# Three tiles of every 32 groups fetched row by row by SyncE and ScalarE, in both passes of a graph layer

## The diff under test

In each pass, of every 32 groups (8 turns, a body), three lend one of their four gathers: place 15 and place 31, fetched row by row by SyncE, and place 30, fetched row by row by ScalarE, which spreads its 128 rows over 28 steps between its own work (four rows a step, eight in every seventh). ScalarE copies all three tiles into the gather buffers. In pass 2 SyncE issues 8 rows in each group's step beside the edge features, which are now loaded two groups at a time. Where a body is incomplete some places don't lend: 35 of 403 groups do in each pass. The dummy group is gone. The loops of ScalarE and VectorE in pass 2 and of GpSimd in both now hold 8 turns. The statistics of the first 95 strips are aggregated during the last turns of pass 1, and those of the rest are merged with them afterwards.

```diff
+BODY = 8
+SPAN = BODY * R
+PLACES = {15: 0, 31: 1, 30: 2}
+BODIES = TURNS // BODY
+NUMBERED = (BODIES * 16, BODIES * 16, (BODIES - 1) * 16)
+SPLICED = ((BODIES + 1) * BODY, BODIES * BODY, BODIES * BODY)
+SUPPLIERS = 3
...
-        side = sb("side", [P, D])
-        side_row = sb("side_row", [1, P], I32)
...
+        lone = msg[:, :, :, :].rearrange("p b j c -> p (b j c)")
+        side = lone[:, 0:3 * D].rearrange("p (n c) -> p n c", n=3)
+        side_row = lone[0:1, 3 * D:3 * D + 3 * P].rearrange("p (n c) -> p n c", n=3).bitcast(I32)
+        side2 = scanE[:, :, :, :].rearrange("p b j c -> p (b j c)")[:, 0:6 * D].rearrange("p (n c) -> p n c", n=3)
+        side_row2 = keepC[0:1, :, :].rearrange("p b e -> p (b e)")[:, 0:6 * P].rearrange("p (n c) -> p n c", n=3).bitcast(I32)
...
+        def lent1(i, r):
+
+            which = PLACES.get((i * R + r) % SPAN if isinstance(i, int) else r % SPAN, -1)
+            g = i * R + r if isinstance(i, int) else SPAN
+            lends = which >= 0 and (g >= SPAN or which == 1) and (g < BODIES * SPAN or which == 0)
+            return which if lends else -1
+
+        def lent2(i, r):
+
+            which = PLACES.get((i * R + r) % SPAN if isinstance(i, int) else r % SPAN, -1)
+            g = i * R + r if isinstance(i, int) else 0
+            lends = which >= 0 and 0 <= g < BODIES * SPAN and (g < T0 // BODY * SPAN or which < 2)
+            return which if lends else -1
+
+        def body_turn(i, r):
+
+            return (i + r // R) // BODY * BODY if isinstance(i, int) else i + r // SPAN * BODY
+
+        def fetch_number(eng, row, which, group, done):
+            with nc.allow_non_contiguous_dma(reason="a column of 128 indices becomes a row"):
+                eng.dma_start(row[:, which, :], src_m[:, bass.ds(group * J + (J - 1), 1)].rearrange("p a -> a p")
+                              ).then_inc(done[which], 16)
+
+        def fetch_rows(eng, kind, row, which, p0, p1, table, to, done):
+            for p in range(p0, p1, 4):
+                _, four = nc.values_load_multi_w_load_instructions(
+                    row[0:1, which, p:p + 4], engines=[kind], min_val=0, max_val=N - 1,
+                    skip_runtime_bounds_check_because="a source node's number is below N, as the gathers take it too")
+                for n, node in enumerate(four):
+                    eng.dma_start(to[p + n:p + n + 1, which, :], table[bass.ds(node, 1), :]).then_inc(done[which], 16)
...
-            with sp.Fori(1, SIDES) as n:
-                with nc.allow_non_contiguous_dma(reason="a column of 128 indices becomes a row"):
-                    sp.dma_start(side_row[:, :], src_m[:, bass.ds(n * (SG * J) + (SG * J - 1), 1)].rearrange("p a -> a p")
-                                 ).then_inc(s_siderow, 16)
-                sp.wait_ge(s_spliced, n * SUPER)
+                    sp.dma_start(gb[:, n:n + 1], v.rearrange("(c a) -> c a", a=1)).then_inc(s_wb, 16)
+
+            SP = mybir.EngineType.SP
+            fetch_number(sp, side_row, 1, SPAN - 1, s_number)
+            sp.wait_ge(s_number[1], 16)
+            fetch_number(sp, side_row, 0, SPAN + (SPAN // 2 - 1), s_number)
+            fetch_rows(sp, SP, side_row, 1, 0, P, x, side, s_fetched)
+            with sp.Fori(1, BODIES) as n:
+                fetch_number(sp, side_row, 1, n * SPAN + (SPAN - 1), s_number)
+                sp.wait_ge(s_number[0], n * 16)
                 sp.sem_inc(s_tick, 1)
-                sp.wait_ge(s_siderow, n * 16)
+                sp.wait_ge(s_spliced[0], n * BODY)
                 sp.sem_inc(s_tick, 1)
-                for p in range(0, P, 4):
-                    _, four = nc.values_load_multi_w_load_instructions(
-                        side_row[0:1, p:p + 4], engines=[mybir.EngineType.SP], min_val=0, max_val=N - 1,
-                        skip_runtime_bounds_check_because="a source node's number is below N, as the gathers take it too")
-                    for k, node in enumerate(four):
-                        sp.dma_start(side[p + k:p + k + 1, :], x[bass.ds(node, 1), :]).then_inc(s_siderows, 16)
-                sp.wait_ge(s_siderows, n * (16 * P))
-                sp.sem_inc(s_side, SUPER)
+                fetch_rows(sp, SP, side_row, 0, 0, P, x, side, s_fetched)
+                fetch_number(sp, side_row, 0, n * SPAN + (SPAN + SPAN // 2 - 1), s_number)
+                sp.wait_ge(s_number[1], n * 16 + 16)
+                sp.sem_inc(s_tick, 1)
+                sp.wait_ge(s_spliced[1], n * BODY)
+                sp.sem_inc(s_tick, 1)
+                fetch_rows(sp, SP, side_row, 1, 0, P, x, side, s_fetched)
+            sp.wait_ge(s_number[0], BODIES * 16)
+            sp.wait_ge(s_spliced[0], BODIES * BODY)
+            fetch_rows(sp, SP, side_row, 0, 0, P, x, side, s_fetched)
...
-            def load_group(i, r):
-                sp.dma_start(ea[:, r, :, :].rearrange("p j c -> p (j c)"),
-                             ea_v[:, bass.ds(i * R + r, 1), :].rearrange("p g c -> p (g c)")).then_inc(s_ea[r], 16)
+            def load_pair(i, r):
+                sp.dma_start(ea[:, r % R:r % R + 2, :, :].rearrange("p g j c -> p g (j c)"),
+                             ea_v[:, bass.ds(i * R + r, 2), :]).then_inc(s_ea[r % R // 2], 16)
...
+            def body(i, steps):
+                for k in steps:
+                    if k % 2 == 0 and not (isinstance(i, int) and i * R + k < R):
+                        sp.wait_ge(s_T, freed(i, k + 1, R))
+                        load_pair(i, k)
+                    which, part = k // (SPAN // 2), k % (SPAN // 2)
+                    if part == 0:
+                        if isinstance(i, int):
+                            sp.wait_ge(s_number[which], i * 2 + (NUMBERED[which] + 16))
+                            sp.wait_ge(s_spliced[which], i + SPLICED[which])
+                        else:
+                            sp.wait_ge(s_number[which], i * 2 + (NUMBERED[which] + 16))
+                            sp.sem_inc(s_tick, 1)
+                            sp.wait_ge(s_spliced[which], i + SPLICED[which])
+                            sp.sem_inc(s_tick, 1)
+                        if which == 1 and not (isinstance(i, int) and i + BODY >= BODIES * BODY):
+                            fetch_number(sp, side_row2, 0, i * R + (SPAN + SPAN // 2 - 1), s_number)
+                        if which == 0 and not (isinstance(i, int) and i == 0):
+                            fetch_number(sp, side_row2, 1, i * R + (SPAN - 1), s_number)
+                    fetch_rows(sp, SP, side_row2, which, part * 8, part * 8 + 8, kv_table, side2, s_fetched2)
...
+                    some = J - 1 if lent(i, r) >= 0 else J
                     for j in range(some):
...
                 def splice(r):
-                    act.wait_ge(s_side, whole_turns(i, r))
+                    which = lent1(i, r)
+                    act.wait_ge(s_fetched[which], body_turn(i, r) * (16 * P // BODY) + (16 * P if which == 1 else 0))
                     act.wait_ge(s_sum, freed(i, r, R))
-                    act.copy(kvg[:, r % R, J - 1, 0:D], side[:, :]).then_inc(s_spliced, SUPER)
+                    act.copy(kvg[:, r % R, J - 1, 0:D], side[:, which, :]).then_inc(s_spliced[which], BODY)
+
+                def own_rows(r):
+                    whole = i >= BODY and i < BODIES * BODY if isinstance(i, int) else True
+                    at = (i * R + r) % SPAN if isinstance(i, int) else r
+                    if not whole or (isinstance(i, int) and not 0 <= r < R):
+                        return
+                    if at == 0:
+                        fetch_number(act, side_row, 2, body_turn(i, r) * R + (SPAN - 2), s_number)
+                    if at == 1:
+                        act.wait_ge(s_number[2], body_turn(i, r) * (16 // BODY))
+                        act.sem_inc(s_tick, 1)
+                        act.wait_ge(s_spliced[2], body_turn(i, r))
+                        act.sem_inc(s_tick, 1)
+                    if 1 <= at <= 28:
+                        c0, c1 = ((at - 1) * 32) // 28, (at * 32) // 28
+                        fetch_rows(act, ACTE, side_row, 2, c0 * 4, c1 * 4, x, side, s_fetched)
 
                 for r in steps:
                     if live(r):
                         front_copy(r)
+                    own_rows(r)
                     if live(r - 2):
                         back_copy(r - 2)
-                    if from_side(i, r + 1):
+                    if lent1(i, r + 1) >= 0:
                         splice(r + 1)
 
-            pipeline(act, turn1, 2, stride=SUPER)
+            pipeline(act, turn1, 2, stride=BODY)
...
+                def splice(r):
+                    which = lent2(i, r)
+                    act.wait_ge(s_fetched2[which], body_turn(i, r) * (16 * P // BODY) + 16 * P)
+                    act.wait_ge(s_msg, freed(i, r, R))
+                    act.copy(kvg[:, r % R, J - 1, :], side2[:, which, :]).then_inc(s_spliced[which], BODY)
+
+                def own_rows(r, half):
```

(117 more changed lines are left out.)

114 lines of the change are left out of this document (51 added, 63 removed).

## The computation

```python
# layer 1: mean and maximum of neighbours, two batch norms, then a layer norm
agg_sum = segment_sum(x[src], dst)
h_mean  = agg_sum / max(deg, 1)
out1 = batch_norm(x @ W_self1 + h_mean @ W_neigh1)
agg_max = segment_max(relu(x @ W_pool + b_pool)[src], dst)
out2 = batch_norm(x @ W_self2 + agg_max @ W_neigh2)
x = layernorm(x + leaky_relu(out1 + out2))
# layer 2: edge attention with 8 heads of 12
K, Q, V = x @ Wk + bk, x @ Wq + bq, x @ Wv + bv
E = edge_attr @ We + be
score = exp(clip(sum_head(K[src] * Q[dst] / sqrt(12) * E), -5, 5))
out = segment_sum(V[src] * score, dst) / (segment_sum(score, dst) + 1e-6)
x = layernorm(x + out)
```

## Where the time went without the edit

| | |
|---|---|
| time, median of 3 runs | 4148.69 us (4147.87 to 4150.11) |
| time of the profiled execution | 4137.53 us |
| its span in the trace | 4135.8 us |
| TensorE busy | 3743.2 us (91%) |
| GpSimd busy | 3063.4 us (74%), 3,211 indirect gathers |
| VectorE busy | 2327.4 us (56%) |
| ScalarE busy | 1503.5 us (36%) |
| gathers from x, pass 1 | 1,598 in 1514.0 us, mean 947 ns; idle before them 488.0 us, of which 470.4 us is issue |
| gathers from the K/V table, pass 2 | 1,613 in 1527.2 us, mean 947 ns; idle before them 503.5 us, of which 475.7 us is issue |

### Its profile

One profiled execution on the slowest core, in us unless ns is written; L12 is line 12 of the kernel. 1 busy time (PEld: TensorE's weight loads), 2 busy tenths in 40 slices (PEclk: granted clock), 3 DMA queues, 4 the chain that ended last, 5 costly groups with the idle time before them and its releaser, 6 DMA issues.

```text
span 4135.8 us, 110239 instructions
## 1 busy us (share of the span) xinstructions
PE 3743.2 (91%) x30382; PEld 3242.6 (78%) x30382; DVE 2327.4 (56%) x5943; ACT 1503.5 (36%) x4225; POOL 3063.4 (74%) x3231
## 2 busy tenths in 40 slices
PE   7989889899988899898799999999999999999998
PEld 6777777777777777777678888888888888888887
DVE  6555555555555555555655555555555555555676
ACT  3333333333333333333443333333333333333344
POOL 7777777777777777777467777777777777777775
PEclk9999999999999999999899999999999999999998
DMA  3112221221212211221144444444444444444443
GB/s 95 42 42 42 42 42 42 42 42 42 42 42 42 42 41 42 42 42 41 38 123 118 118 119 118 117 119 118 117 119 119 116 119 118 117 119 119 117 127 99
DMA packets 214700, 335.23 MB, mean 81 GB/s; under 512 B 78781, under 2 KB 162424, under 8 KB 214312
## 3 DMA queue, kind: packets, MB, share of 16 engines
q0 software_dynamic: 128560, 237.31, 23.5%
q1 hardware_dynamic: 85752, 93.24, 7.7%
HBM read 323.10 MB, written 7.22 MB: 80 GB/s over the span
## 4 chain that ended last, share of the span: by engine, by line
POOL 40%; issue 31%; PE 16%; DMA 8%; DVE 4%; POOLq 1%; ACT 1%; DVEq 0%; ACTq 0%; SPq 0%
POOL kvg L506 40%; DMA kvg<-kv_table,idx 5%; PE bank L1251 3%; PE bank L1262 2%; DMA kvg<-in_x_dram,idx 2%; PE bank L1311 2%; PE bank L1294 2%; PE bank L1253 1%; DVE prod L1067 1%; PE bank L1303 1%; DVE msg L1091 1%; PE bank L1412 1%; PE bank L1431 1%; PE bank L1421 1%; PE bank L1448 1%
## 5 line engine op out<-in xcount | busy, mean ns | idle before, releaser
L506 POOL DMA_INDIRECT kvg<-kv_table,idx x1613 | 1527.2, 947 | 503.5 <-issue 475.7
L506 POOL DMA_INDIRECT kvg<-in_x_dram,idx x1598 | 1514.0, 947 | 488.0 <-issue 470.4
L812 DVE TENSOR_TENSOR_SCAN scan<-keepC,scan,bank 96x512 f32<-96x512 bf16 x404 | 515.4, 1276 | 499.2 <-PE bank L1262 456.3
L1251 PE MATMUL bank<-ident,kvg 128*96 128x128 f32 x3232 | 452.4, 284 | 197.7 <-DMA kvg<-in_x_dram,idx 144.6
L1251 PEld LDWEIGHTS bank<-ident,kvg 128*96 128x96 f32 x3232 | 377.9, 168 | 243.9 <-DMA kvg<-in_x_dram,idx 184.4
L1412 PE MATMUL bank<-ident,S 128*64 128x128 f32 x3232 | 431.4, 277 | 135.6 <-DVE S L795 132.2
L1056 DVE TENSOR_TENSOR prod<-kvg,bank 128x384 f32<-128x384 f32 x404 | 223.5, 553 | 556.8 <-DMA kvg<-kv_table,idx 427.5
L1311 PEld LDWEIGHTS bank<-S,scanE 128*96 128x96 f32 x3232 | 338.7, 166 | 233.5 <-issue 226.9
L1412 PEld LDWEIGHTS bank<-ident,S 128*64 128x64 f32 x3232 | 344.1, 137 | 224.6 <-issue 224.6
L594 ACT COPY scanE<-bank 128x384 f32<-128x384 f32 x404 | 193.7, 479 | 765.4 <-PE bank L1303 759.8
L1431 PE MATMUL bank<-qwin,scan 64*128 64x96 f32 x3232 | 457.8, 282 | 0.0
(11 more groups left out here) (164 smaller groups left out, 5120.1 us busy)
## 6 DMA issues: line engine op xcount, KB each, us to landing
ea<-in_edge_attr_dram SPq DMA_DIRECT2D x402, 192.0 KB
side<-in_x_dram SPq DMA_DIRECT2D x1920, 0.4 KB
kvg<-kv_table,idx POOLq DMA_INDIRECT x1613
kvg<-in_x_dram,idx POOLq DMA_INDIRECT x1598
kv_table<-stage SPq DMA_DIRECT2D x6, 672.0 KB, 3.3
xN<-in_x_dram SPq DMA_DIRECT2D x6, 336.0 KB, 3.2
out_dram<-stage SPq DMA_DIRECT2D x5, 384.0 KB
src_all<-in_src_groups_dram SPq DMA_DIRECT2D x1, 804.0 KB
```

Of the source, the lines that this page charges most:

```text
L506: pool.indirect_dma_start(out=to[:, q, j, :], out_offset=None, in_=table, in_offset=bass.IndirectOffsetOnAxis(ap=idx[:, q, j:j + 1], axis= ...
L812: dve.tensor_tensor_scan(out=scan[:, r % 2, :], data0=keepC[:, r % 2, :], data1=bank[2 + r % 2][0:D, :], initial=scan[:, (r + 1) % 2, GE - ...
L1251: pe.matmul(bank[0][0:D, j:GE:J], xg[:, r % R, j, 0:D], ident[:, :], start=True, stop=True)
```

## On the chip

Slower: a run takes 2.3% more time than it did.

The changed kernel takes 4240.19 us (4232.48 to 4248.47, 4 runs) against 4148.28 us before: a ratio of 1.0233, 95% interval 1.0218 to 1.0248, so 92 us slower. The profiled execution has a span of 4233.2 us, 97.4 us more than before.

A forecast was written before the change was run, and what follows sets the result against it. GpSimd's gathers were taken as the limit, at 4.87 us a group after the change. 57 fewer gathers (71 us), shorter drains and the joint gave about 80 us, so 4,069; about 7 us lost made 4,076 us, range 4,058 to 4,122.

The forecast's parts named there:

- what bounded the kernel before, and the count: Both passes: GpSimd sets the pace at 1.247 us a gather; 57 fewer gathers save 71 us, and TensorE's 4.61 us steps allow it.
- gathers are some 6 us ahead of the message step, which should absorb most of this: Pass 2: the gathers' lead of some 6 us was to absorb most of the delay from ScalarE's row fetches.
- about 7 us lost: Loss expected from issuing row fetches, taken off the full gain of about 80 us.
- the forecast 6.7 us: ScalarE in pass 2: length of every seventh loaded step, which carries eight rows; other loaded steps about 4.6 of 4.87 us.
- SyncE's load: Pass 2: SyncE's 8 rows a group take 4.06 us and leave 0.8 us for half an edge load, which should do.
- the first pass and the joints: Pass 1: gathers from 1,598 to 1,577; each drain roughly 3 us shorter; aggregates moved from between the passes, about 3 us net.
- A sum with a term that had no source: ScalarE in pass 2: 1.8 us busy, 2.1 to 2.4 us for rows, plus window register load: about 4.6 us of 4.87.
- The other side as forecast: Pass 2: ScalarE's rows stretch 308 loaded steps to 5.2 us, costing 65 against 36 us won; about 4,177 us; slower 0.09.

## Looking back

### Why the prediction was wrong

The forecast was 4,076 us and faster; the kernel took 4,240 us, 92 us slower than before.

**The main cause.** In the second pass ScalarE's steps with eight fetched rows, and the turns of the loops of VectorE and ScalarE, now eight turns of work long, make TensorE wait some 1 to 2.3 us at a time, and behind many of these waits its clock is at 1.2 instead of 2.4 GHz for 3 to 20 us. The waits themselves are small: TensorE was idle for 91 us in the pass, less than the 133 us of before. But the clock was at 1.2 GHz for 385 us of the pass, 198 us behind waits for ScalarE and 171 us at the loop turns. So TensorE was busy for 2,045 us instead of 1,885 with the same matmuls, at a mean granted clock of 0.91 instead of 1.00, and the pass became 118 us longer. With ScalarE's rows of that pass taken out the kernel took 4,139.6 us; with four rows in a step and never eight, which leaves 16 of 128 rows out, 4,142.5 us; with the loops written out and all rows kept, 4,154.2 us; with ScalarE's rows out and the loops written out, 4,141.9 us. Without both causes SyncE's queue, which loads the edge features between its rows, held the kernel back. With half of SyncE's rows left out the two causes together cost 149 us: 4,251.4 us with them, 4,101.9 us without. What each costs alone was not measured there.

**Right: what bounded the kernel before, and the count.** The forecast said that GpSimd sets the pace at 1.247 us a gather, that 57 gathers go, and that TensorE can step in 4.61 us. 1,577 gathers were left in each pass, and TensorE's steps at full clock were 4.61 us. But in the changed second pass GpSimd no longer set the pace: it started 358 gathers in 500 us instead of 401. With the loops written out, no rows by ScalarE and half of SyncE's rows left out, it did again: in the profiled execution (4,088.3 us, the fastest of four; their median is 4,101.9) the second pass took 1,986 us for 1,588 gathers, 1.25 us each.

**Wrong: "gathers are some 6 us ahead of the message step, which should absorb most of this", with about 7 us lost.** This is the step that failed. A lead of the gathers protects only what waits for gathers, and nothing that the forecast had read shows these 6 us: in the kernel before, VectorE's first product waited for a gather's landing in 302 of 404 groups, 427.5 us in all. ScalarE's lateness reached TensorE on another path, the window copy for the next queries, which has no such lead. Two groups of four rows and the copies between them made that step 7.2 us long on ScalarE (from one window copy to the next), near the forecast 6.7 us, and TensorE waited 44 times, 59.4 us. And the forecast priced a wait by its length, though the clock behind it costs more: 160 us of added busy time. By an estimate from these rows, TensorE's 1,885 busy us of before and the 91 us of waits make 1,976 us, about the 1,967 us of 1,577 gathers; at full clock the waits would have nearly fitted, and the pass took 2,136 us.

**Wrong: the loops had no price.** The forecast didn't look at what happens where a loop of eight turns ends. Both engines stood still for 3.0 and 3.3 us there, once in 32 groups. Written out, they didn't, and 86 us were gone. Which of the two engines costs this was not taken apart. Why they stand still was not tried either, but the trace speaks for the loading of instructions: in the second pass the queue that loads them moved 285 packets instead of 13, and at each of the nine turns two or more of them start 1.4 to 2.5 us before VectorE goes on.

**Mis-sized: SyncE's load, "which should do".** The forecast left 0.8 us a group for half a feature load. Measured, two groups took 9.7 to 10.0 us of SyncE's queue, since a load takes 1.3 us with what surrounds it and 16 rows up to 8.7. This didn't hurt the kernel as changed, which took 4,251.4 us with half of these rows left out. It cost 40 us (36 by the ratios to the kernel before) once ScalarE's rows and the loop turns were gone: 4,141.9 us with all of SyncE's rows, 4,101.9 us with half of them.

**Missed: the paired feature loads.** The forecast gave them no price. With two groups in one transfer of 384 KB the gathers of every other group landed about 1 us later than those of the group between; with nothing lent in the second pass the kernel took 4,147.8 us with paired and 4,131.4 us with single loads. The Trainium skill, in "DMA: Bandwidth & Descriptors", section "Issuing engines are not separate DMA queues", says that transfers started by the scalar, sync or gpsimd engine run on the same 16 DMA engines and interleave. The later landings are in line with that; the two runs show a price of 16 us and don't show the mechanism.

**Mis-sized: the first pass and the joints.** The first pass gained 14 us where 26 were forecast. Its clock went from 0.98 to 0.96, and TensorE waited for ScalarE's copies of fetched tiles 11 times, 29.7 us, where 15 waits had been 11.1 us; no run takes these apart. The two aggregates between the passes fell from 2.83 to 0.23 us each, yet the stretch between the passes, forecast some 6 us shorter, went only from 89 to 88 us. The end after the last gather gained 5 us where 3 were forecast.

**A sum with a term that had no source.** The forecast put a step of ScalarE at 4.6 us: 1.8 us of work, 2.1 to 2.4 us for four or five rows at SyncE's rate, and a register load for the window. At SyncE's 4.06 us for eight rows four are 2.03 us and five are 2.54, and the register load, for which nothing was read, must then be 0.4 to 0.7 us. The first four rows of an eight-row step held ScalarE up for 1.67 us; the four behind them, with that register load, for 3.18 us.

**The other side as forecast** named ScalarE's rows, with steps of 5.2 us all through and 4,177 us. The engine was right and the mechanism wrong: with four rows in each of 28 steps and never eight, no wait for the window copy was left. So that this side came nearer to the 4,240 us than the forecast did is in part luck.

The Trainium skill, "TensorE: Matmul & The Clock Gate", section "Part 1: The HAM clock gate", states that the array is throttled by default and activity releases it, with 1.2 and 2.4 GHz as the two levels. The trace agrees on the levels: only these two stand in it, and before, with TensorE paced evenly, at waits of mostly 0.2 to 0.7 us a step, the clock stayed at 1.00 in every window from 2,500 to 4,000 us.

### What to carry to other kernels

Where TensorE is over 90% busy and paced by another engine, look at the longest single wait that a change can cause, not at the mean load it adds: even waits of 0.4 us a step cost nothing here, and waits of 1.2 us or more in some steps cost 160 us through the clock. Added work on a helping engine is spread evenly, in pieces short enough that its next copy for TensorE is on time (four rows a step, not eight in every seventh), and the queue that feeds TensorE's operands is budgeted with what surrounds a transfer, here 1.3 us instead of 0.4. When a pair of causes is suspected, take away each alone and both, and look which limit holds the kernel then: here the gains of 100, 86 and 98 us all ended at 4,140 to 4,154 us, as a third limit came up, and with half of that third load out the pair cost 149 us.

### What the runs showed that was not expected

- In the second pass of the changed kernel all falls of the clock but one stand behind single waits of 1.2 to 2.3 us (the one has 0.73 us ahead of it), but not each such wait has one: of waits of 1.57, 1.21 and 1.38 us between 3,001 and 3,077 us, only the first had a fall behind it. With ScalarE's rows out and the loops written out, some stretches of 3.4 us at 1.2 GHz stand behind waits of no more than 0.5 to 0.9 us. At 1.2 GHz a step of pass 2 takes 8.5 us, more than GpSimd's 5.0, so TensorE falls behind by some 3.5 us a step and then runs without reserve.
- The turn of a long loop stops VectorE and ScalarE for 3.0 and 3.3 us. GpSimd, with 32 groups in its own loop, shows no such stop: with half of SyncE's rows out it was never idle for more than 0.4 us between two gathers of the second pass.
- A transfer of twice the size, at the same bytes in all, goes with late landings of another queue's small transfers, and costs enough to matter (16 us).
